# W_ih gets its own stage, an earlier load, and maxima spread over the steps of a fill tile

## The chip, the cores and the metric

The kernel runs on one core of one Trainium2 chip. A core has five engines with an instruction queue each: TensorE (PE, matrix products into PSUM), VectorE (DVE), ScalarE (ACT), GpSimd (POOL) and SyncE (SP, which here only issues DMAs). The engines run side by side and wait for each other through semaphores. The metric is the time of one execution on the device in microseconds; before the change it is 1842.02 us, the median of 3 runs (1841.2 to 1842.82).

## The reference

`x` is (16, 256, 512): 16 sequences of 256 steps. Two layers are added to it, one after the other.

```python
# layer 0
a = attention over 8 block sums of x (needs all of x)          # one row per sequence
u = layernorm(x + a @ Wo.T) * gamma + beta
g, up = mx(u) @ mx(w_gate).T, mx(u) @ mx(w_up).T               # mx: block floating point, 32 per block
x = x + mx(silu(g) * up) @ mx(w_down).T
# layer 1: a GRU over the 256 steps, then a linear layer with routed low-rank experts
gi = x @ W_ih + b_ih                                           # for all steps at once
for t in range(256):
    gh = h @ W_hh + b_hh
    r, z = sigmoid(gi_r + gh_r), sigmoid(gi_z + gh_z)
    h = (1 - z) * tanh(gi_n + r * gh_n) + z * h
x = x + hs @ W.T + bias + sum over 2 of 16 experts of share * (hs @ A_e.T) @ B_e.T
```

`W_ih` and `W_hh` are (512, 1536), and `WL` below is `W`, all `A` and the router's first matrix side by side, (512, 832).

## The kernel before, in words

The 4096 rows (16 sequences by 256 steps) are cut into 32 tiles of 128 rows, that is 8 time steps of 16 sequences. After a first stage the kernel runs as a pipeline over tiles: in pipeline tile `c`, step `s` (0 to 7) it does the layer norm and quantisation of tile c+4 (Q), the gate and up products of tile c+3 (F), the rest of the down product and `x1` of tile c+2 (E), `gi = x1 @ W_ih` of tile c+1 (I), the 8 recurrent steps of tile c (R), and the last layer of tile c-1 (L). Tiles c = -4 to -1 are the fill: only some of the parts have work. Every engine has the same two loops, `over_pieces` and then `over_tiles`, and inside a step the order on an engine is the order of the calls in its `slot`.

*First stage.* The three feed-forward weights are quantised in 24 pieces of 128 x 1024 float32. SyncE loads a piece into `wst` (two buffers), VectorE takes block maxima and scales, GpSimd scales the piece into `wy`, VectorE rounds it there with the help of `wm`, GpSimd writes the result into `wqn` (it lies in `qfT`) and raises `w_out`, TensorE turns it, ScalarE keeps it in `wq`. Pipeline tile -4 is woven into the second half of it, and SyncE loads the four chunks of `W_hh` (768 KB each) there into `wih[:, 0]` to `wih[:, 3]` (L365). The buffers `wy` and one `wm` are parts of `gi`, which is not otherwise used before tile -1.

*The weights of the GRU.* TensorE multiplies in float16, so each float32 weight is stored as two float16 parts, a high and a low one, after scaling by a power of two that follows from the largest weight. In tile -3 this is done for `W_hh`: VectorE takes the maxima of the four chunks in step 0 (L669) and that of `h`, TensorE turns the two columns into a row (L1269), VectorE computes the scale in step 1 (`scales_in_row`), TensorE spreads it (L1274), ScalarE keeps it (step 2), and in steps 3 to 6 ScalarE writes a high part (L448) and VectorE the low one (L696), one chunk a step. In tile -2 the same is done for `W_ih` and `WL`: the four maxima of `W_ih` (L633), the maximum over them (L636) and that of `WL` (L638) all in step 0, the scale in step 1, the parts of `W_ih` in steps 3 to 6 (L453, L655), and those of `WL` in tile 0.

*Where `W_ih` lies before.* The tile `wih` has five chunks of 1536 float32. `W_ih` chunk k is loaded into `wih[:, k + 1]` (L370), and its two float16 parts are written into `wih[:, k]`. So a load has to wait until the low parts of `W_hh` chunks up to k+1 are made (`whh_lo`), and the high part of chunk k has to wait for the low part of chunk k-1 (`wih_lo`). `WL` is loaded just ahead of it (L367), `bt` (the experts' `B`) behind it (L371). SyncE comes to these in tile -3, step 6 of its own order.

*Around the maxima.* VectorE's order inside a step is: `others(place 0)` (in even steps `inter`, the product of gate and up, and `fam`, its block maxima; in odd steps `f8` and the clip `f8c`), places 1 and 2 (the scales `fe`, `finv`; the norm; `qam`), then `gru_weights` or `input_weights`, then place 3 (`q8` in step 4, its clip `q8c` in step 5). GpSimd multiplies the clipped tiles by their scales (`qf` L976 in odd steps, `qx` L1007 in step 6), adds the attention row (`xs` L969, step 0) and applies gamma and beta (`xg` L986, L988, step 2).

Of the kernel before, what the change touches and what calls it, by code (L numbers as in the profile page):

```python
# [28 lines left out]
ALU = mybir.AluOpType  # L29
ACT = mybir.ActivationFunctionType  # L30
AX_X = mybir.AxisListType.X
# [41 lines left out]
def wait(engine, sem, value):  # L73

    if value > 0:
        engine.wait_ge(sem, value)
# [11 lines left out]
def build(nc, x_steps, h0, ident, pick, block_mask, iota, rms_w, query, WkT, WoT, gamma, beta,  # L88
          ffn_w, W_ih, W_hh, b_ih, b_hh, WL, bias, rb1, rw2T, rb2, gates, BT, x1_dram, out):
    with ExitStack() as ctx:  # L90
        def sb(name, shape, dt=F32):
            return ctx.enter_context(nc.sbuf_tensor(name, shape, dt))
# [17 lines left out]

        wih, wl = sb("wih", [P, KD + 1, GATES]), sb("wl", [P, KD + 1, D + ROUTE])
        wih_parts, wl_parts = (w[:, :, :].bitcast(F16) for w in (wih, wl))
        whh = sb("whh", [P, KD, 2, GATES], F16)
        wq = sb("wq", [P, PIECES, PIECE], BF16)
        bt = sb("bt", [P, XA // P, D])
        proj = sb("proj", [P, D])
        gamma_b, beta_b, bias_b = sb("gamma_b", [P, D]), sb("beta_b", [P, D]), sb("bias_b", [P, D])
        b_i, b_h = sb("b_i", [P, 3 * KD]), sb("b_h", [P, 3 * KD])  # L120
# [56 lines left out]
        wxaT = sb("wxaT", [P, XA // P, P])  # L177


        wst = [sb("wst0", [P, PIECE]), sg_gs[:, 0:PIECE]]  # L180
        qfT_flat = qfT[:, :, :].rearrange("p k n -> p (k n)")
        wy = [gi[:, u * PIECE:(u + 1) * PIECE] for u in range(2)]
        wm = [gi[:, 2 * PIECE:3 * PIECE], sb("wm1", [P, PIECE])[:, :]]
        wqn = [qfT_flat[:, u * PIECE:(u + 1) * PIECE] for u in range(2)]
        wam, we, wnew, wsc, winv = ([sb(f"{x}{u}", [P, PIECE // MXB]) for u in range(2)]
                                    for x in ("wam", "we", "wnew", "wsc", "winv"))
# [132 lines left out]
        @block.sync  # L319
        def _(sp):  # L320

            def piece(turn, u):
                wait(sp, w_y, count_piece(turn, u, -1))
                at = (turn * 2 + u) * P
                sp.dma_start(wst[u][:, :], ffn_w[at:at + P, :]).then_inc(w_loaded[u], 16)

            def loads(c):
                Q, F, E, I, R, L = stages(c)
                if L:
                    wait(sp, x1b_done, count(c - 1, 1))  # L330
                    sp.wait_ge(x1_stored, count(c, 1) * 16)
                    sp.dma_start(x1_in[:, :], rows(x1_dram, c - 1)).then_inc(x1in_loaded, 16)
                if E:
                    wait(sp, x1_done, count(c + 2, 1))
                    sp.dma_start(xres[:, :], rows(x_steps, c + 2)).then_inc(xres_loaded, 16)

            def load_x_in(q):
                wait(sp, xs_done, count(q, 1))
                sp.dma_start(xin[:, :], rows(x_steps, q)).then_inc(xin_loaded, 16)

            def stores(c):
                Q, F, E, I, R, L = stages(c)
                if E:
                    sp.wait_ge(x1_done, count(c + 2, 1, 1))
                    sp.dma_start(rows(x1_dram, c + 2), x1[:, :]).then_inc(x1_stored, 16)
                if L:
                    sp.wait_ge(y_ok, count(c - 1, 1, 1))
                    sp.dma_start(rows(out, c - 1), y[:, :]).then_inc(y_stored, 16)

            def rows(dram, t):  # L350
                return dram[t * P:(t + 1) * P, :]

            def slot(c, s):
                if s == 0:
                    loads(c)
                    if c == -4:
                        load_x_in(0)
                if s == 4 and c + 5 < TILES:
                    load_x_in(c + 5)
                if c == -4:  # L360
                    if s == 3:
                        sp.wait_ge(at_act, 7)
                        sp.dma_start(h[:, :], h0).then_inc(h0_loaded, 16)
                    if 3 <= s < 3 + KD:
                        sp.dma_start(wih[:, s - 3, :], W_hh[:, s - 3, :]).then_inc(whh_loaded, 16)  # L365
                if c == -3 and s == STEPS - 2:
                    sp.dma_start(wl[:, 1:KD + 1, :], WL).then_inc(wl_loaded, 16)  # L367
                    for k in range(KD):
                        sp.wait_ge(whh_lo, min(k + 2, KD))
                        sp.dma_start(wih[:, k + 1, :], W_ih[:, k, :]).then_inc(wih_loaded, 16)  # L370
                    sp.dma_start(bt[:, :, :], BT).then_inc(bt_loaded, 16)  # L371
                if s == STEPS - 1:
                    stores(c)

            over_pieces(piece, nothing, nothing, slot)
            over_tiles(slot)
            sp.wait_ge(y_stored, 16 * TILES)
            sp.wait_ge(x1_stored, 16 * TILES)
# [3 lines left out]
        def _(act):  # L382
# [54 lines left out]
            def weights(c, s):  # L437

                if c in (-3, -2) and s == 2:
                    act.wait_ge(scale_mm, c + 4)  # L440
                    if c == -3:
                        nc.scalar.activation(scale_half[:, :], ps_route[:, 0:4], ACT.Copy, scale=0.5)
                    nc.scalar.activation((scale if c == -3 else scale_l)[:, :], ps_route[:, 0:4],
                                         ACT.Copy).then_inc(scale_kept, 1)
                if c == -3 and 3 <= s < 3 + KD:
                    k = s - 3
                    act.wait_ge(scale_kept, 1)
                    nc.scalar.activation(whh[:, k, 0, :], wih[:, k, :], ACT.Copy, scale=S_W).then_inc(whh_hi, 1)  # L448
                if c == -2 and 3 <= s < 3 + KD:
                    k = s - 3  # L450
                    act.wait_ge(scale_kept, 2)
                    wait(act, wih_lo, k)
                    nc.scalar.activation(wih_parts[:, k, 0:GATES], wih[:, k + 1, :], ACT.Copy,  # L453
                                         scale=S_I).then_inc(wih_hi, 1)
                if c == 0 and s < KD:
                    wait(act, wl_lo, s)
                    nc.scalar.activation(wl_parts[:, s, 0:D + ROUTE], wl[:, s + 1, :], ACT.Copy,
                                         scale=S_L).then_inc(wl_hi, 1)
# [76 lines left out]
        def _(dve):  # L535
# [91 lines left out]
            def input_weights(c, s):  # L627

                at = 2 * KD + 9
                if (c, s) == (-2, 0):  # L630
                    for k in range(KD):
                        dve.wait_ge(wih_loaded, 16 * KD)
                        v.tensor_reduce(chunk_max[:, k:k + 1], wih[:, k + 1, :], AX_X, ALU.max,  # L633
                                        apply_absolute_value=True).then_inc(most_dve, 1)
                    dve.wait_ge(most_dve, at)
                    v.reduce_max(most[:, 0:1], chunk_max[:, :], AX_X).then_inc(most_dve, 1)  # L636
                    dve.wait_ge(wl_loaded, 16)
                    v.tensor_reduce(most[:, 1:2], wl[:, 1:KD + 1, :].rearrange("p k n -> p (k n)"), AX_X, ALU.max,  # L638
                                    apply_absolute_value=True).then_inc(most_dve, 1)
                if (c, s) == (-2, 1):  # L640
                    dve.wait_ge(most_mm, 2)
                    scales_in_row(s, at + 2, least_l, scale_row_l)
                    v.tensor_tensor(product[:, 0:1], scale_row_l[:, 1:2], scale_row[:, 1:2], ALU.mult)\
                        .then_inc(most_dve, 1)
                    v.tensor_copy(product[:, 1:2], scale_row_l[:, 0:1]).then_inc(most_dve, 1)
                    dve.wait_ge(most_dve, at + 9)
                    v.reciprocal(scale_row_l[:, 2:4], product[:, :]).then_inc(most_dve, 1)
                    dve.wait_ge(most_dve, at + 10)
                    v.tensor_tensor(scale_row_l[:, 3:4], scale_row_l[:, 3:4], scale_row[:, 2:3], ALU.mult)\
                        .then_inc(most_dve, 1)  # L650
                if c == -2 and 3 <= s < 3 + KD:
                    k = s - 3
                    dve.wait_ge(scale_kept, 2)
                    dve.wait_ge(wih_hi, k + 1)
                    v.scalar_tensor_tensor(wih_parts[:, k, GATES:2 * GATES], wih[:, k + 1, :], S_I,  # L655
                                           wih_parts[:, k, 0:GATES], ALU.mult, ALU.subtract).then_inc(wih_lo, 1)
                if c == 0 and s < KD:
                    dve.wait_ge(wl_hi, s + 1)
                    n = D + ROUTE
                    v.scalar_tensor_tensor(wl_parts[:, s, n:2 * n], wl[:, s + 1, :], S_L, wl_parts[:, s, 0:n],  # L660
                                           ALU.mult, ALU.subtract).then_inc(wl_lo, 1)
# [242 lines left out]
            def slot(c, s):  # L904
# [10 lines left out]
                    beside(2)  # L915
                if c == -3:
                    gru_weights(s)
                if c in (-2, 0):
                    input_weights(c, s)
                beside(3)  # L920

# [432 lines left out]
```

## Time and profile before

| what | us |
|---|---|
| median of 3 runs (lowest, highest) | 1842.02 (1841.2, 1842.82) |
| the profiled execution's own time | 1841.74 |
| its span, first to last instruction | 1839.9 |
| TensorE matmul busy | 1609.0 (87%) |
| VectorE busy | 1511.1 (82%) |
| ScalarE busy | 661.5 (36%) |
| GpSimd busy | 511.7 (28%) |
| first stage and fill, up to the first store of `x1` | 281.65 |

The span is what the trace covers; the execution's own time is 1.84 us more. Busy times are sums over the span and overlap between engines. The mean granted clock of TensorE is 0.935 of full speed.

### The profile page before, as it was taken

To read this page: it belongs to the slowest core of one execution; us is meant where nothing else is said; L and a number is where in the kernel's file an instruction comes from. 1 tells how busy PE (TensorE), PEld (TensorE's weight loads), DVE (VectorE), ACT (ScalarE), POOL (GpSimd) and SP (SyncE) were. 2 spreads that over 40 slices of the span, in tenths; PEclk is the share of its full clock that TensorE was granted. 3 is DMA by queue.
4 is the path that set the end of the run, shared out by engine and by line. 5 is a ranking of instruction groups with operands and counts; after the bars stand their busy time and mean duration, and the time that the engine had idled before them with its cause. 6 is when DMAs were issued, how large, how long until landed. Compare 5 with 4: busy or idle time off the path is not lost.

```text
span 1839.9 us, 76467 instructions
## 1 busy us (share of the span) xinstructions
PE 1609.0 (87%) x32972; PEld 1252.7 (68%) x32972; DVE 1511.1 (82%) x5651; ACT 661.5 (36%) x1712; POOL 511.7 (28%) x571
## 2 busy tenths in 40 slices
PE   5422246899999999999999999999999999999986
PEld 2211114788777777877777777787777877778874
DVE  8999988888888888888888888888888888887654
ACT  1111123444443434344343444434434344334331
POOL 4445423222222222222222222222222222221001
PEclk8755568999999999999999999999999999999997
DMA  6413121000100010000000100000000000000000
GB/s 250 162 63 132 54 92 32 29 9 32 31 32 32 32 32 32 32 32 32 32 26 31 32 32 31 32 32 32 32 32 32 32 31 32 26 26 24 22 15 19
DMA packets 35411, 80.12 MB, mean 44 GB/s; under 512 B 4865, under 2 KB 5249, under 8 KB 34689
## 3 DMA queue, kind: packets, MB, share of 16 engines
q1 hardware_dynamic: 28080, 63.09, 9.8%
q10 hardware_dynamic: 6992, 12.13, 1.9%
q8 instruction: 260, 4.26, 1.0%
q14 instruction: 79, 0.64, 0.1%
HBM read 58.43 MB, written 16.78 MB: 41 GB/s over the span
## 4 chain that ended last, share of the span: by engine, by line
PE 72%; DVE 23%; issue 2%; ACT 1%; DMA 1%; POOL 0%; DVEq 0%; ACTq 0%; SPq 0%; POOLq 0%
PE ps_rn L1254 22%; PE ps_gi L1148 11%; PE ps_z L1254 9%; PE ps_gate_up L1087 6%; PE ps_down L1105 6%; PE ps_base L1157 4%; PE ps_gate_up L1081 4%; PE ps_base L1201 3%; PE ps_route L1157 3%; DVE gi L567 2%; DVE gi L564 1%; DVE wam L541 1%; DVE gi L569 1%; DVE wm L564 1%; DVE fe L766 1%
## 5 line engine op out<-in xcount | busy, mean ns | idle before, releaser
L1254 PE MATMUL ps_rn<-hT,whh 128*128 128x32 f16 x16320 | 449.0, 176 | 37.1 <-DVE hT L704 37.0
L1254 PEld LDWEIGHTS ps_rn<-hT,whh 128*128 128x128 f16 x16320 | 434.9, 96 | 63.6 <-DVE hT L704 56.2
L976 POOL TENSOR_TENSOR qf<-f8c,fe 128x512 bf16<-128x512 bf16 x128 | 135.6, 1059 | 902.5 <-DVE f8c L783 885.8
L1148 PE MATMUL ps_gi<-x1T,wih 128*128 128x128 f16 x4608 | 288.6, 219 | 1.2 <-ACT gi L512 1.2
L1148 PEld LDWEIGHTS ps_gi<-x1T,wih 128*128 128x128 f16 x4608 | 270.3, 98 | 25.7 <-issue 1.7
L521 ACT ACTIVATE r_tanh<-r_pre,scale_half 128x64 f32<-128x64 f32 x256 | 89.0, 348 | 452.1 <-DVE r_pre L724 452.1
L1254 PE MATMUL ps_z<-hT,whh 128*128 128x32 f16 x8160 | 243.3, 176 | 0.0
L1254 PEld LDWEIGHTS ps_z<-hT,whh 128*128 128x128 f16 x8160 | 222.7, 96 | 0.0
L512 ACT ACTIVATE gi<-ps_gi,b_i,scale_x 128x128 f32<-128x128 f32 x384 | 144.4, 456 | 200.7 <-PE ps_gi L1148 200.7
L718 DVE TENSOR_TENSOR r_half<-ps_rn,gi 128x64 f32<-128x64 f32 x256 | 56.6, 221 | 143.8 <-PE ps_rn L1254 143.7
L1081 PE MATMUL ps_gate_up<-wq,qxT 128*128 128x512 bf16 x512 | 136.0, 389 | 13.3 <-DVE inter L798 13.3
L523 ACT ACTIVATE z_tanh<-z_pre,scale_half 128x64 f32<-128x64 f32 x256 | 89.0, 348 | 161.3 <-DVE z_pre L734 161.3
L1087 PE MATMUL ps_gate_up<-wq,qxT 128*128 128x512 bf16 x512 | 138.2, 394 | 2.1 <-ACT sg_gs L472 2.1
L1105 PE MATMUL ps_down<-wq,qfT 128*128 128x512 bf16 x512 | 133.3, 383 | 0.0
L1157 PE MATMUL ps_base<-wl,hT 128*128 128x512 f16 x384 | 97.1, 391 | 0.0
L525 ACT ACTIVATE n<-n_pre,scale_half 128x64 f32<-128x64 f32 x256 | 89.0, 348 | 12.3 <-DVE n_pre L741 1.0
L798 DVE TENSOR_TENSOR inter<-ps_gate_up,sg_gs 128x512 f32<-128x512 f32 x128 | 87.3, 682 | 7.2 <-PE ps_gate_up L1087 7.0
L759 DVE TENSOR_REDUCE fam<-inter 128x16 f32<-128x512 f32 x128 | 87.8, 686 | 4.4
L472 ACT ACTIVATE sg_gs<-ps_gate_up 128x512 f32<-128x512 f32 x128 | 74.1, 579 | 42.8 <-PE ps_gate_up L1081 42.8
L777 DVE SCALAR_TENSOR_TENSOR f<-inter,finv 128x512 fp8e4<-128x512 f32 x128 | 87.6, 684 | 0.0
L1087 PEld LDWEIGHTS ps_gate_up<-wq,qxT 128*128 128x128 bf16 x512 | 43.1, 99 | 59.9 <-issue 27.5
L1105 PEld LDWEIGHTS ps_down<-wq,qfT 128*128 128x128 bf16 x512 | 48.4, 99 | 49.5 <-issue 4.1
(200 smaller groups left out, 2680.2 us busy)
## 6 DMA issues: line engine op xcount, KB each, us to landing
wih<-in_x_steps ACTq DMA_DIRECT2D x32, 256.0 KB, 5.3
xin<-in_x_steps SPq DMA_DIRECT2D x32, 256.0 KB, 3.5
xres<-in_x_steps SPq DMA_DIRECT2D x32, 256.0 KB, 3.1
x_dram<-x SPq DMA_DIRECT2D x32, 256.0 KB, 2.2
x_in<-x_dram SPq DMA_DIRECT2D x32, 256.0 KB, 2.7
out_rows<-y SPq DMA_DIRECT2D x32, 256.0 KB, 2.1
wst<-in_ffn_w SPq DMA_DIRECT2D x12, 512.0 KB, 3.2
sg_gs<-in_ffn_w SPq DMA_DIRECT2D x12, 512.0 KB, 3.3
```

Source lines behind the costliest of these rows:

```text
L512: last = nc.scalar.activation(gi_gate(i, g)[:, k, :], ps_gi[:, k * P:(k + 1) * P], ACT.Identity, bias=b_i[:, g * KD + k:g * KD + k + 1], s ...
L521: nc.scalar.activation(r_tanh[:, :], r_pre[:, :], ACT.Tanh, scale=HALF_S_INV).then_inc(r_ok, 1)
L523: nc.scalar.activation(z_tanh[:, :], z_pre[:, :], ACT.Tanh, scale=HALF_S_INV).then_inc(z_ok, 1)
L525: nc.scalar.activation(n[:, :], n_pre[:, :], ACT.Tanh, scale=HALF_S_INV).then_inc(n_ok, 1)
L759: v.tensor_reduce(am[:, :], blocked(src[:, :]), AX_X, ALU.max, apply_absolute_value=True).then_inc(small, 1)
L976: g.tensor_tensor(blocked(qf[:, :]), blocked(f8c[:, :]), spread(fe16[:, :]), ALU.mult).then_inc(qf_done, 1)
L1081: last = mm(ps_gate[:, :], qxT[:, k, :], w_ffn(0, n, k), start=k == 0, stop=k == KD - 1)
L1087: last = mm(ps_up[:, :], qxT[:, k, :], w_ffn(8, n, k), start=k == 0, stop=k == KD - 1)
L1105: last = mm(ps_down[:, :], qfT[:, i, :], w_down(i), start=i == 0, stop=i == NF * KD - 1)
L1148: last = mm(ps_gi[:, j * P:(j + 1) * P], wih_parts[:, k, at:at + P], x1T[:, x, k, :], start=k + w + x == 0, stop=k == KD - 1 and w == 1)
L1157: last = mm(out, hT[l % 2][:, 2 * k + x, :], wl_parts[:, k, begin:begin + n], start=k + w + x == 0, stop=stop and w == 1)
L1254: last = mm(ps[:, (at + j) * 2 * B:(at + j + 1) * 2 * B], whh[:, k, u, gate * D + j * P:gate * D + (j + 1) * P], hx(t)[:, 2 * k:2 * k + 2, ...
```

## The change

The diff does four things. `wih` loses its fifth chunk and now holds the float16 parts alone once `W_hh` is done. A new tile `stage` of 2 x 1536 float32 takes over what were `wst0`, `wm1` and `bt`, and `W_ih` is loaded in float32 into the two halves of `gi` and the two halves of `stage`. Those are free once the last piece is quantised, so the four loads are issued in SyncE's order at tile -3, step 0, after `w_out` has reached 24; `WL` follows them, and `bt` comes in tile -1 after the last low part of `W_ih`, since it lies in `stage`. And the maxima are taken in tile -3: one chunk of `W_ih` in each of steps 2 to 5, the maximum over them in step 6, that of `WL` in step 7, each at the end of `gru_weights`'s place in its step. ScalarE's high parts wait for all low parts of `W_hh` instead of the low part of the chunk before.

```diff
-        wih, wl = sb("wih", [P, KD + 1, GATES]), sb("wl", [P, KD + 1, D + ROUTE])
+        wih, wl = sb("wih", [P, KD, GATES]), sb("wl", [P, KD + 1, D + ROUTE])
...
-        bt = sb("bt", [P, XA // P, D])
+        stage = sb("stage", [P, 2 * GATES])
+        bt = stage[:, 2 * PIECE:3 * PIECE].rearrange("p (m n) -> p m n", m=XA // P)
...
-        wst = [sb("wst0", [P, PIECE]), sg_gs[:, 0:PIECE]]
+        wst = [stage[:, 0:PIECE], sg_gs[:, 0:PIECE]]
+        wih_staged = [x[:, u * GATES:(u + 1) * GATES] for x in (gi, stage) for u in range(2)]
...
-        wm = [gi[:, 2 * PIECE:3 * PIECE], sb("wm1", [P, PIECE])[:, :]]
+        wm = [gi[:, 2 * PIECE:3 * PIECE], stage[:, PIECE:2 * PIECE]]
...
-                if c == -3 and s == STEPS - 2:
+                if (c, s) == (-3, 0):
+                    sp.wait_ge(w_out, PIECES)
+                    for k in range(KD):
+                        sp.dma_start(wih_staged[k], W_ih[:, k, :]).then_inc(wih_loaded, 16)
                     sp.dma_start(wl[:, 1:KD + 1, :], WL).then_inc(wl_loaded, 16)
-                    for k in range(KD):
-                        sp.wait_ge(whh_lo, min(k + 2, KD))
-                        sp.dma_start(wih[:, k + 1, :], W_ih[:, k, :]).then_inc(wih_loaded, 16)
+                if (c, s) == (-1, 0):
+                    sp.wait_ge(wih_lo, KD)
                     sp.dma_start(bt[:, :, :], BT).then_inc(bt_loaded, 16)
...
                     act.wait_ge(scale_kept, 2)
-                    wait(act, wih_lo, k)
-                    nc.scalar.activation(wih_parts[:, k, 0:GATES], wih[:, k + 1, :], ACT.Copy,
+                    act.wait_ge(whh_lo, KD)
+                    nc.scalar.activation(wih_parts[:, k, 0:GATES], wih_staged[k], ACT.Copy,
                                          scale=S_I).then_inc(wih_hi, 1)
...
-                if (c, s) == (-2, 0):
-                    for k in range(KD):
+                if c == -3 and 2 <= s < 2 + KD:
+                    k = s - 2
+                    if k == 0:
+                        dve.wait_ge(most_mm, 1)
                         dve.wait_ge(wih_loaded, 16 * KD)
-                        v.tensor_reduce(chunk_max[:, k:k + 1], wih[:, k + 1, :], AX_X, ALU.max,
-                                        apply_absolute_value=True).then_inc(most_dve, 1)
+                    v.tensor_reduce(chunk_max[:, k:k + 1], wih_staged[k], AX_X, ALU.max,
+                                    apply_absolute_value=True).then_inc(most_dve, 1)
+                if (c, s) == (-3, 6):
                     dve.wait_ge(most_dve, at)
                     v.reduce_max(most[:, 0:1], chunk_max[:, :], AX_X).then_inc(most_dve, 1)
+                if (c, s) == (-3, 7):
                     dve.wait_ge(wl_loaded, 16)
                     v.tensor_reduce(most[:, 1:2], wl[:, 1:KD + 1, :].rearrange("p k n -> p (k n)"), AX_X, ALU.max,
                                     apply_absolute_value=True).then_inc(most_dve, 1)
...
-                    v.scalar_tensor_tensor(wih_parts[:, k, GATES:2 * GATES], wih[:, k + 1, :], S_I,
+                    v.scalar_tensor_tensor(wih_parts[:, k, GATES:2 * GATES], wih_staged[k], S_I,
                                            wih_parts[:, k, 0:GATES], ALU.mult, ALU.subtract).then_inc(wih_lo, 1)
...
-                if c in (-2, 0):
+                if c in (-3, -2, 0):
                     input_weights(c, s)
```

## Rows read from the trace of the kernel before

**Rows 1.** The page, the chain that ended last: shares of the span by engine.

```profile
PE 72%; DVE 23%; issue 2%; ACT 1%; DMA 1%; POOL 0%; DVEq 0%; ACTq 0%; SPq 0%; POOLq 0%
```

**Rows 2.** Timeline of SyncE, stores of `x1`: start, duration, queue, line, operation.

```profile
441.64 0.33 SPq L345 DMA_DIRECT2D x_dram<-x  x1
...
1583.31 0.33 SPq L345 DMA_DIRECT2D x_dram<-x  x1
```

**Rows 3.** Busy time by stretches; x counts instructions, PEclk is the granted clock.

```profile
core 0: us, PE busy (x) PEld busy (x) DVE busy (x) ACT busy (x) POOL busy (x), PEclk, DMA share, GB/s
...
226.40:251.50 25.10, 14.23 (x45) 4.92 (x44) 24.14 (x42) 9.21 (x10) 9.97 (x7) 0.63 0.31 98
251.50:254.00 2.50, 0.00 (x0) 0.00 (x0) 0.00 (x1) 0.00 (x0) 0.00 (x0) 1.00 1.00 410
254.00:264.40 10.40, 0.00 (x0) 0.00 (x0) 10.37 (x7) 0.00 (x0) 0.00 (x0) 0.56 0.18 70
264.40:271.60 7.20, 5.75 (x19) 2.52 (x20) 4.19 (x15) 1.26 (x3) 1.84 (x3) 0.50 0.00 0
```

**Rows 4.** Timeline of VectorE; in brackets the idle time before and its releaser.

```profile
254.00 6.73 DVE L633 TENSOR_REDUCE chunk_max<-wih 128x1 f32<-128x1536 f32 x4 [2.50 <-DMA wih<-in_W_ih]
...
260.84 3.61 DVE L638 TENSOR_REDUCE most<-wl 128x1 f32<-128x3328 f32 x1
...
271.59 0.69 DVE L798 TENSOR_TENSOR inter<-ps_gate_up,sg_gs 128x512 f32<-128x512 f32 x1 [2.63 <-PE ps_gate_up L1087]
```

**Rows 5.** Timelines of GpSimd (the last piece) and SyncE (the loads of `W_ih`).

```profile
214.01 1.91 POOL L959 TENSOR_TENSOR qfT<-gi,wsc 128x1024 bf16<-128x1024 f32 x1 [3.15 <-DVE gi L569]
...
239.54 8.99 SPq L370 DMA_DIRECT2D wih<-in_W_ih  x4
```

**Rows 6.** DMA issues of 205 to 260 us: count, KB each, median us to landing.

```profile
wih<-in_W_ih SPq DMA_DIRECT2D x4, 768.0 KB, 4.3
wl<-in_WL SPq DMA_DIRECT2D x1, 1664.0 KB, 6.8
```

**Rows 7.** Timelines of VectorE and GpSimd, 229 to 269 us, the instructions named.

```profile
229.78 0.69 DVE L777 SCALAR_TENSOR_TENSOR f<-inter,finv 128x512 fp8e4<-128x512 f32 x1
229.79 1.80 POOL L988 TENSOR_TENSOR xg<-xg,beta_b 128x512 f32<-128x512 f32 x1
230.51 1.37 DVE L783 TENSOR_SCALAR f8c<-f 128x512 bf16<-128x512 fp8e4 x1
...
241.33 2.55 POOL L976 TENSOR_TENSOR qf<-f8c,fe 128x512 bf16<-128x512 bf16 x1 [8.32 <-DVE f8c L783]
242.90 1.27 DVE L783 TENSOR_SCALAR q8c<-q 128x512 bf16<-128x512 fp8e4 x1
...
249.68 0.69 DVE L759 TENSOR_REDUCE fam<-inter 128x16 f32<-128x512 f32 x1
249.92 1.26 POOL L969 TENSOR_TENSOR xs<-xin,proj 128x512 f32<-128x512 f32 x1
250.41 0.81 DVE L766 TENSOR_SCALAR fe<-fam 128x16 f32<-128x16 f32 x1
...
267.91 1.05 POOL L976 TENSOR_TENSOR qf<-f8c,fe 128x512 bf16<-128x512 bf16 x1 [16.73 <-PE ps_turn L1096]
267.92 1.04 DVE L649 TENSOR_TENSOR scale_row_l<-scale_row_l,scale_row 1x1 f32<-1x1 f32 x1
```

**Rows 8.** Waits of 214 to 270 and 196 to 300: us in total, times, longest.

```profile
DVE inter L798 <- PE ps_gate_up L1087: 2.9, 1, 2.9
...
ACT wih L453 <- DVE wih L655: 7.2, 3, 3.5
```

**Rows 9.** Three lines of VectorE over the span: ns min/median/max, first and last start.

```profile
L783 DVE TENSOR_SCALAR f8c<-f x128: 426/427/1373, 230.5 to 1706.0; 128x512 bf16<-128x512 fp8e4 x128
...
L766 DVE TENSOR_SCALAR fe<-fam x128: 151/167/932, 228.3 to 1702.7; 128x16 f32<-128x16 f32 x128
...
L759 DVE TENSOR_REDUCE fam<-inter x128: 686/686/689, 227.2 to 1701.5; 128x16 f32<-128x512 f32 x128
```

## The prediction

> **What bounds the kernel now.** I read the page's chain that ended last first [rows 1]: TensorE has 72% of it and VectorE 23%, so by stage now the one and now the other sets the pace. Next came the stores of `x1` in order of time [rows 2]: from that of tile 4 to that of tile 28 one follows another every (1583.31 - 441.64) / 24 = 47.57 us. Nothing that the diff touches is in use in that train, so what the fill ahead of it gains or loses moves the whole train and the end by as much. The question is what happens between the last piece of the first stage (about 216 us) and the start of the train.
>
> The table by stretches [rows 3] cuts that fill. In 226.4 to 251.5, most of fill tile -3, VectorE is busy 24.14 of 25.10 us: it is the bound. In 251.5 to 254.0 no engine has any work, and the DMA engines are 1.00 busy at 410 GB/s. In 254.0 to 264.4 VectorE alone works, 10.37 of 10.40. VectorE's instructions in order of time [rows 4] say what these are: a wait of 2.50 us for `W_ih`, then its four maxima (6.73 us together), a small one over those, and the maximum of `wl` (3.61). After them VectorE waits 2.63 us for TensorE at the `inter` of step (-2,2), as TensorE's `up` stands behind the scale of `W_ih`.
>
> **The change, part by part.** *The load.* Before, SyncE issues the four loads of `W_ih` from 239.54 on, over 8.99 us [rows 5], each held by a low part of `W_hh`, since they share one buffer. After, the last piece holds them: GpSimd's last `qfT` starts at 214.01 and takes 1.91 [rows 5], so the first issue is due at 216.0. One such load of 768 KB (0.79 MB) lands in 4.3 us by the median, the 1664 KB (1.70 MB) of `wl` in 6.8 [rows 6]: 0.92 MB more for 2.5 us, 367 GB/s. The last of four lands at 216.0 + 4.3 + 3 x 0.79/0.367 = 226.7. If the queue served all four and `wl` together (4.85 MB), it would be 216.0 + 6.8 + 3.15/0.367 = 231.4. VectorE comes to the first maximum at 229.8: it stands behind the scales of step 2, where the `f8` of 229.78 stands now [rows 7]. So I take no wait, and keep a wait of 1.6 us as the other end. The wait in rows 4 goes: **-2.50**.
>
> *What is queued behind the new waits.* SyncE's wait for the last piece holds the four loads, `wl` (read at 260.84 now, near 254 after) and the `xin` of tile 2, which GpSimd's `xs` of 249.92 reads [rows 7]. All are issued within some 3 us of 216.0, 30 us before they are read: nothing. SyncE's wait at (-1,0) for the low parts of `W_ih` holds `bt`, first read in tile 1, and the `xin` of tile 4, read a tile later: nothing. VectorE's two waits at (-3,2) are the load above and one that step 1 has already waited for. ScalarE's new wait, for all low parts of `W_hh`, stands a tile behind the last of them: nothing. ScalarE's old wait, for VectorE's `wih_lo`, goes: 7.2 us in three [rows 8]. But VectorE then still makes the low parts in its own order, and never waited for ScalarE's high parts there: nothing gained.
>
> *The maxima.* The same six instructions run on the same engine, 6.73 + 3.61 us and the small one, now inside tile -3, where VectorE is the bound. Their cost is moved and not hidden: **0**. It would be hidden where VectorE waits anyway, and in this whole stretch it waits for TensorE once, the 2.9 us ahead of the first `inter` [rows 8], which comes before them. No other engine comes late by them: each step that takes a maximum gives TensorE and ScalarE 1.7 us more (6.73/4).
>
> *What the maxima separate.* Four instructions of VectorE last far longer than their like, and each lies beside one of GpSimd [rows 7, 9]. The `f8c` of (-3,3) takes 1.37 us, with a median of 0.427 for its line; it starts at 230.51, in GpSimd's `xg`, which ends at 229.79 + 1.80 = 231.59. The `q8c` of (-3,5), of the same form, takes 1.27 at 242.90; `qf` runs until 241.33 + 2.55 = 243.88. The `fe` of (-2,0) takes 0.81 at 250.41, median 0.167; `xs` runs until 251.18. The last of the scale row takes 1.04 at 267.92, for one element; `qf` runs from 267.91 for 1.05. A reduction shows nothing of this: the `fam` of 249.68 has `xs` beside it from 249.92 on and takes 0.69, and of the 128 `fam` none took over 0.689.
>
> Now put the maxima between. The first (229.8 to 231.5) takes the place beside `xg`, which without `f8` beside it needs some 1.3 and ends near 231.1; `f8c` comes near 232.2, with GpSimd free: 1.37 - 0.43 = **-0.94**. The fourth comes between the `whh` of (-3,5) and `q8c`. `qf`, which now outlasts that `whh` by 0.9 us, ends under the maximum: 1.27 - 0.43 = **-0.84**. The maximum of `wl` comes between the last `f8c` of tile -3 and the `inter` of (-2,0); `qf` (1.05) and `xs` (1.26) end under its 3.61: 0.81 - 0.17 = **-0.64**. The scale row still meets a `qf`, but earlier in itself: that `qf` waits for TensorE's turn, which I put at 261.0, and the row's second instruction comes at 261.7, so 0.35 of waiting stays of 0.9: **-0.5**. Bounds of the four together: nothing, if each stall goes over to the next instruction of its kind, and 0.94 + 0.84 + 0.64 + 0.9 = 3.3. Below nothing lies a maximum that GpSimd does hold, 1.3 for a whole `xg`; the `fam` speaks against it. I take 2.9, near the upper end, as I followed each place through the instructions that surround it.
>
> The Trainium skill's "SBUF — State Buffer", section "Who interferes with whom", says that VectorE and GpSimd share one pair of ports, that whoever finds it taken stands still until the other is done, and that on trn2 `tensor_reduce` never needs it. By it the moved maxima hold nobody and are held by nobody, and the sum stands; by the opposite rule, that every instruction of VectorE is held, the first maximum would lose 1.3 and the sum be that much smaller. The `fam` of rows 7 agrees with the page.
>
> Sum: -2.50 - 0.94 - 0.84 - 0.64 - 0.5 = **-5.4 us**, complete when TensorE has the scale of `W_ih`. The wait of 2.63 stays, as it is behind that scale. From (-2,2) on every engine has the same work in the same order, and shifts. The profiled execution took 1841.74 (span 1839.9): 1836.3 against it. The median of the three runs shown lies 0.28 above it, so half of that on top: **1836.4**, and for this forecast alone 1834.5 to 1838.0.
>
> **Rivals.** *Only the wait goes*: the four stalls move to neighbours. 1842.0 - 2.5 = 1839.5. For it: `b_i` (-3,3) and other short instructions stand where a stall can land. Against it: in three of four places the maximum is longer than what is left of GpSimd's work.
>
> *Nothing reaches the end*: a wait for TensorE opens between (-3,4) and (-2,2) and takes the gain back. 1842.0. For it: TensorE's granted clock in these stretches is 0.63 and 0.50 [rows 3], the latter being the 1.2 GHz level. Against it: in rows 8 VectorE waits for TensorE only ahead of the first `inter`, and TensorE gets 1.7 us more in every step concerned.
>
> *The load comes late, and the kernel is slower.* Place: the first maximum at (-3,2), which waits for all four loads at once, with all of VectorE's work behind it. Price: the landing less 229.8. It decides from a landing at 235.2 (229.8 + 5.4), and is slower by over 0.2% from 239. With 2.2 us for what a load takes beyond its bytes (4.3 - 0.79/0.367), that is a rate under 3.15 / (235.2 - 218.2) = 185 GB/s. At that rate, with the engines' time split over all 4.85 MB, the landing is 218.2 + 26.2 = 244.4, the wait 14.6, and the kernel takes 1842.0 - 5.4 + 14.6 = 1851. For it: it is the only place where one wait holds the bounding engine. Against it: 410 GB/s in rows 3 when nothing else held the loads back.
>
> *The clock helps.* TensorE idles through two rows of rows 3, 12.9 us, and then runs at 0.50. If the shorter pause left it at the 2.4 GHz level, its 5.75 busy us of the next row would halve; about half of them (the scale products and `up`) lie on VectorE's way: 1836.4 - 1.4 = 1835.0. Against it: in tile -3 the same matmuls are spread over more time.
>
> **Chances.** The forecast 0.58, only the wait 0.22, nothing 0.08, the late load 0.06, the clock 0.06. Less than 0.2% (3.7 us) can't be told from no change here, so faster means under 1838.3. The forecast and the clock rival are faster but for 0.06 at their upper edge, and of only-the-wait a sixth is: faster 0.62, the same 0.31, slower 0.07. The range, 1834.2 to 1840.4, leaves out the late load, most of "nothing" and a little below.
>
> **What would show it.** Right: no wait at the first maximum; `W_ih` landed by about 227; no stretch without work ahead of (-2,0); `f8c` (-3,3) and `q8c` (-3,5) near 0.43 and `fe` (-2,0) near 0.17; the `inter` of (-2,2) near 266.2 and not 271.59; a period of 47.57 as before. Wrong: a DMA wait at (-3,2), a wait of VectorE for TensorE at (-3,4), (-3,6) or (-2,0), equal stalls at other short instructions, or an early `inter` of (-2,2) with an end that isn't.

## The result and the profile after

The changed kernel takes 1835.78 us (median of 8, 1833.53 to 1838.0) against 1841.63 (median of 8) before: a ratio of 0.9971, with a 95% interval of 0.9961 to 0.9982. That is 5.85 us less, a small gain that is clear of its uncertainty. The profiled execution has a span of 1835.2 and a time of its own of 1837.82, one of the longer of the eight.

The fill by stretches, with the columns of [rows 3]: from the `inter` of (-3,2) to the maximum of `wl`, that maximum, and from there to the `inter` of (-2,2); last the first steps of tile -1. (The maximum of `wl` now stands ahead of the `inter` of (-2,0), so the first cut is not quite that of before.)

```profile
core 0: us, PE busy (x) PEld busy (x) DVE busy (x) ACT busy (x) POOL busy (x), PEclk, DMA share, GB/s
...
226.60:253.80 27.20, 12.10 (x36) 4.13 (x37) 26.48 (x43) 8.62 (x9) 7.17 (x5) 0.63 0.15 61
253.80:257.30 3.50, 2.34 (x10) 0.82 (x7) 3.50 (x2) 0.60 (x1) 2.27 (x2) 0.72 0.01 1
257.30:265.50 8.20, 4.33 (x19) 2.11 (x20) 5.09 (x20) 1.26 (x3) 1.83 (x3) 0.82 0.12 33
...
292.00:298.00 6.00, 5.27 (x29) 3.04 (x28) 3.51 (x10) 1.68 (x3) 1.84 (x3) 0.61 0.06 22
```

The 2.50 us in which no engine worked and the 10.40 in which VectorE worked alone are gone. Fill tile -3 is longer for the four maxima, and beside the maximum of `wl` (253.8 to 257.3) TensorE and GpSimd now work too. In the last line, the first steps of tile -1, TensorE is at 0.61 of full clock; the same steps before (298.1 to 304.1 there) had 1.00. More on that below.

VectorE and GpSimd in order of time, the lines that answer to [rows 4, 7]:

```profile
229.93 1.74 DVE L639 TENSOR_REDUCE chunk_max<-gi 128x1 f32<-128x1536 f32 x1
229.98 1.26 POOL L996 TENSOR_TENSOR xg<-xg,beta_b 128x512 f32<-128x512 f32 x1
232.30 0.43 DVE L791 TENSOR_SCALAR f8c<-f 128x512 bf16<-128x512 fp8e4 x1
...
245.48 2.55 POOL L984 TENSOR_TENSOR qf<-f8c,fe 128x512 bf16<-128x512 bf16 x1 [11.63 <-DVE f8c L791]
247.05 1.75 DVE L639 TENSOR_REDUCE chunk_max<-stage 128x1 f32<-128x1536 f32 x1
248.71 0.42 DVE L791 TENSOR_SCALAR q8c<-q 128x512 bf16<-128x512 fp8e4 x1
...
253.78 3.61 DVE L646 TENSOR_REDUCE most<-wl 128x1 f32<-128x3328 f32 x1
254.95 1.27 POOL L977 TENSOR_TENSOR xs<-xin,proj 128x512 f32<-128x512 f32 x1
258.74 0.17 DVE L774 TENSOR_SCALAR fe<-fam 128x16 f32<-128x16 f32 x1
...
260.46 1.05 POOL L984 TENSOR_TENSOR qf<-f8c,fe 128x512 bf16<-128x512 bf16 x1 [4.25 <-DVE f8c L791]
262.72 0.15 DVE L657 TENSOR_TENSOR scale_row_l<-scale_row_l,scale_row 1x1 f32<-1x1 f32 x1
265.49 0.69 DVE L806 TENSOR_TENSOR inter<-ps_gate_up,sg_gs 128x512 f32<-128x512 f32 x1 [2.63 <-PE ps_gate_up L1095]
```

The first maximum has no wait ahead of it. `xg` takes 1.26 beside it, not 1.80, and the maximum keeps its 1.74. The clips `f8c` and `q8c` take 0.43 and 0.42, `fe` 0.17, the last of the scale row 0.15. `qf` still lasts 2.55, and now ends (248.03) under a maximum. The `inter` of (-2,2) starts at 265.49 and not at 271.59, with the same 2.63 ahead of it.

SyncE's loads and two stores of the train, as in [rows 5, 2]:

```profile
216.14 0.80 SPq L371 DMA_DIRECT2D gi<-in_W_ih  x2
216.98 1.13 SPq L371 DMA_DIRECT2D stage<-in_W_ih  x2
...
438.53 0.33 SPq L347 DMA_DIRECT2D x_dram<-x  x1
...
1580.00 0.33 SPq L347 DMA_DIRECT2D x_dram<-x  x1
```

The train's period is (1580.00 - 438.53) / 24 = 47.56 us, as before.

### The profile page after: what moved, and what is told of

Same layout as the page of the kernel before. It is cut to its first block, busy times and chain, and to the rows that moved or that the text cites. A ratio compares the mean times of both kernels' runs of the same rounds, so it can differ in the third digit from the quotient of the medians.

```text
span 1835.2 us, 76469 instructions
## 1 busy us (share of the span) xinstructions
PE 1610.1 (88%) x32972; PEld 1253.7 (68%) x32972; DVE 1507.2 (82%) x5651; ACT 661.3 (36%) x1712; POOL 511.2 (28%) x571
## 4 chain that ended last, share of the span: by engine, by line
PE 74%; DVE 22%; issue 3%; ACT 1%; POOL 0%; DMA 0%; DVEq 0%; ACTq 0%; POOLq 0%
PE ps_rn L1262 22%; PE ps_gi L1156 11%; PE ps_z L1262 10%; PE ps_gate_up L1095 6%; PE ps_down L1113 6%; PE ps_base L1165 4%; PE ps_gate_up L1089 4%; PE ps_base L1209 3%; PE ps_route L1165 3%; DVE gi L571 2%; DVE gi L568 1%; DVE wam L545 1%; DVE gi L573 1%; DVE stage L568 1%; DVE fe L774 1%
```

## The experiments

### The early load alone

```diff
-                if c == -3 and 2 <= s < 2 + KD:
-                    k = s - 2
-                    if k == 0:
-                        dve.wait_ge(most_mm, 1)
+                if (c, s) == (-2, 0):
+                    for k in range(KD):
                         dve.wait_ge(wih_loaded, 16 * KD)
...
-                if (c, s) == (-3, 6):
+                        v.tensor_reduce(chunk_max[:, k:k + 1], wih_staged[k], AX_X, ALU.max,
...
-                if (c, s) == (-3, 7):
```

> The new stage and the early load stay, the six maxima go back into one block at step (-2,0), as before the change. Theory A (the gain is the wait plus four stalls of VectorE beside GpSimd, which the spread maxima separate): the wait for W_ih is gone, the stalls are back (f8c of (-3,3) 1.37 us, q8c of (-3,5) 1.27, fe of (-2,0) 0.81, last of the scale row 1.04), the inter of (-2,2) starts near 269.2 (271.6 + 0.1 - 2.5), and the time is near 1841.6 - 2.5 = 1839. Theory B (the early load alone is the gain, the rest is chance): the inter near 265.5 and a time near 1835.8.

Measured: 1840.14 us against 1841.47, a ratio of 0.9988 (0.9978 to 0.9998). VectorE in order of time:

```profile
230.60 1.37 DVE L787 TENSOR_SCALAR f8c<-f 128x512 bf16<-128x512 fp8e4 x1
...
242.98 1.27 DVE L787 TENSOR_SCALAR q8c<-q 128x512 bf16<-128x512 fp8e4 x1
...
249.48 0.69 DVE L802 TENSOR_TENSOR inter<-ps_gate_up,sg_gs 128x512 f32<-128x512 f32 x1 [0.56 <-PE ps_gate_up L1091]
...
250.93 0.38 DVE L770 TENSOR_SCALAR fe<-fam 128x16 f32<-128x16 f32 x1
...
251.50 3.41 DVE L637 TENSOR_REDUCE chunk_max<-gi 128x1 f32<-128x1536 f32 x2
...
265.41 1.05 DVE L653 TENSOR_TENSOR scale_row_l<-scale_row_l,scale_row 1x1 f32<-1x1 f32 x1
...
269.08 0.69 DVE L802 TENSOR_TENSOR inter<-ps_gate_up,sg_gs 128x512 f32<-128x512 f32 x1 [2.62 <-PE ps_gate_up L1091]
```

No wait stands ahead of the maxima at 251.50, and three of the stalls are back in full. The fourth, `fe`, is back at 0.38, as a wait of 0.56 for TensorE stands ahead of the `inter` two places before it and GpSimd's `xs` has nearly ended by then. From the `inter` of (-3,2) to that of (-2,2) it is 269.08 - 226.60 = 42.48 us, against 45.08 before and 38.80 after the change. So in these profiles the early load is worth 2.6 of the 6.28 us of this stretch, and where the maxima stand is worth the other 3.7. Theory B falls. By the medians the early load gains less than that, 1.3 us (1841.47 - 1840.14), where 2.5 were expected. Its profile has the longest tile -1 of all (32.44 us between the first two stores of `x1`, see below), which would explain it, but that is one execution of ten.

### The load late on purpose

```diff
                     sp.wait_ge(w_out, PIECES)
+                    sp.wait_ge(gs_done, 2)
                     for k in range(KD):
```

> As the changed kernel, but the loads of W_ih and WL wait for the second gate silu of tile 0 besides, which ends near 230.0: the load is late on purpose, by about 14 us. Theory A: VectorE waits at its first maximum for the landing near 240 to 241, about 10.5 us, with everything behind it; the inter of (-2,2) starts near 275.8 and the time is near 1835.8 + 10 = 1846, slower than before. Rival (other work fills the wait, or the first maximum is not on the path): under 1841.

Measured: 1846.99 against 1841.47, a ratio of 1.0024 (1.0013 to 1.0034): slower. SyncE and VectorE:

```profile
229.87 0.80 SPq L372 DMA_DIRECT2D gi<-in_W_ih  x2
...
239.95 1.75 DVE L640 TENSOR_REDUCE chunk_max<-gi 128x1 f32<-128x1536 f32 x1 [10.13 <-DMA stage<-in_W_ih]
...
274.83 0.69 DVE L807 TENSOR_TENSOR inter<-ps_gate_up,sg_gs 128x512 f32<-128x512 f32 x1 [1.93 <-PE ps_gate_up L1096]
```

The first maximum waits 10.13 us, and nothing fills them. The `inter` came 1.0 ahead of the expected 275.8, as its own wait for TensorE is 1.93 and not 2.63. The wait also gives the length of the four loads: 239.95 - 229.87 = 10.08 us from the first issue to the last landing. The loads take as long in the changed kernel (median from issue to landing 5.2 us for the two into `gi` and 8.1 for the two into `stage`; here 5.1 and 8.0), so an estimate of the landing there is 216.14 + 10.08 = 226.2, 3.7 us ahead of the first maximum. By this estimate a load that is later by up to 3.7 us costs nothing, and one that is later by some 10 us (3.7 + 6.28) takes the whole gain back.

### The four maxima in one block

```diff
-                if c == -3 and 2 <= s < 2 + KD:
-                    k = s - 2
...
+                if (c, s) == (-3, 2):
+                    dve.wait_ge(most_mm, 1)
+                    dve.wait_ge(wih_loaded, 16 * KD)
+                    for k in range(KD):
+                        v.tensor_reduce(chunk_max[:, k:k + 1], wih_staged[k], AX_X, ALU.max,
...
```

> All four maxima of W_ih in step (-3,2), the other two where the change has them. Theory A: the block lies beside xg, so f8c of (-3,3) stays at 0.43; nothing lies between whh of (-3,5) and q8c any more, so that q8c is back at about 1.27; fe of (-2,0) stays at 0.17. The inter of (-2,2) starts near 265.5 + 0.85 = 266.3. Rival (it is the spreading over steps as such): two or more stalls are back and the inter starts after 267.

Measured: 1836.09 us in a single run. VectorE and GpSimd:

```profile
236.31 0.43 DVE L790 TENSOR_SCALAR f8c<-f 128x512 bf16<-128x512 fp8e4 x1
...
246.19 2.62 POOL L983 TENSOR_TENSOR qf<-f8c,fe 128x512 bf16<-128x512 bf16 x1 [8.32 <-DVE f8c L790]
247.82 1.27 DVE L790 TENSOR_SCALAR q8c<-q 128x512 bf16<-128x512 fp8e4 x1
...
258.70 0.18 DVE L773 TENSOR_SCALAR fe<-fam 128x16 f32<-128x16 f32 x1
...
265.46 0.69 DVE L805 TENSOR_TENSOR inter<-ps_gate_up,sg_gs 128x512 f32<-128x512 f32 x1 [2.63 <-PE ps_gate_up L1094]
```

`q8c` is back at 1.27 and alone; the others stay short. In this execution the `inter` of (-3,2) came at 225.72, with a shorter wait for TensorE, so the starts don't compare, but the distance does: 265.46 - 225.72 = 39.74, which is 0.94 more than 38.80, where 0.85 was expected. It is not spreading as such that gains, but one maximum in each place where an instruction would meet GpSimd's.

### A copy beside `xg`

```diff
                         dve.wait_ge(wih_loaded, 16 * KD)
+                        v.tensor_scalar(scratch[:, :], wih_staged[0], 1.0, None, ALU.mult)
```

> As the changed kernel, with one more instruction ahead of the first maximum: a tensor_scalar that copies 128x1536 float32 into a tile that nobody reads. A tensor_scalar of 128x1024 takes 0.68 us in the trace, so this one about 1.0 alone. Theory A (an instruction of this kind and GpSimd's xg exclude each other, a reduction and xg do not): either the copy lasts well over 1.0 (to the end of xg, 1.3) or xg lasts over 2.0 instead of 1.26, while the reduction behind it keeps its 1.74. Rival (VectorE's reductions were only lucky in their place; any pair can overlap): copy 1.0 and xg 1.26 side by side.

Measured: 1840.09 us in a single run. VectorE and GpSimd:

```profile
229.76 0.95 DVE L640 TENSOR_SCALAR scratch<-gi 128x1536 f32<-128x1536 f32 x1
229.82 2.02 POOL L998 TENSOR_TENSOR xg<-xg,beta_b 128x512 f32<-128x512 f32 x1
...
230.63 1.74 DVE L641 TENSOR_REDUCE chunk_max<-gi 128x1 f32<-128x1536 f32 x1
```

The copy came 0.06 us ahead of `xg` and takes its 0.95; `xg` ends at 231.84, which is 230.71, where the copy ends, and some 1.1 more. So `xg` stood still under the copy, and ran on beside the reduction that follows. The rival falls. This is what the Trainium skill's "SBUF — State Buffer" says in "Who interferes with whom": of VectorE's kinds some take a pair of ports that GpSimd needs, and a `tensor_reduce` on trn2 doesn't. The 2.02 and 1.74 agree with it. The time of 1840.09 is that of one execution and no price of the copy: its first store of `x1` (276.33) is 0.77 us later than in the changed kernel's first profile, the next is as far from it (31.05), and 1.6 us go at one place in the train (679.05 - 629.92 = 49.13 us between two stores in place of 47.5).

### TensorE's order in the fill

```diff
-                if c in (-3, -2):
-                    weights_scales(c, s)
...
                 others(c, s, Q, F, E, I, L)
+                if c in (-3, -2):
+                    weights_scales(c, s)
```

> As the changed kernel, but in fill tiles -3 and -2 TensorE does the gate, up and down groups of a step first and the two products for the scales behind them. Theory A (the two waits of VectorE that are left in the fill, 2.94 at the inter of (-3,2) and 2.63 at that of (-2,2), are there only because up stands behind the scale product in TensorE's order): both go, the inter of (-2,2) starts near 265.5 - 5.5 = 260.0, and the time is near 1835.8 - 5.5 = 1830.3. The load of W_ih is then only just in time (landed about 226.2, first maximum at about 227.0). Rival (TensorE or ScalarE is the bound there by itself): the waits stay in half or more, 1833 to 1836.

Measured: 1831.31 against 1842.32, a ratio of 0.9940 (0.9926 to 0.9953). VectorE's waits in 214 to 270 (us in total, times, longest), and its two `inter`:

```profile
DVE inter L806 <- PE ps_gate_up L1095: 0.4, 1, 0.4
...
223.97 0.69 DVE L806 TENSOR_TENSOR inter<-ps_gate_up,sg_gs 128x512 f32<-128x512 f32 x1 [0.36 <-PE ps_gate_up L1095]
...
260.07 0.69 DVE L806 TENSOR_TENSOR inter<-ps_gate_up,sg_gs 128x512 f32<-128x512 f32 x1
```

Of 5.6 us of waiting 0.4 are left. The `inter` of (-2,2) starts at 260.07 where 260.0 was expected: 5.4 us earlier than in the changed kernel. These two waits were in the kernel before as well; the change had only moved them. By the medians it is 4.5 us under the changed kernel (1835.78 - 1831.31), 1 us less than expected.

### TensorE kept at work in tile -2

```diff
+                for _ in range({(-2, 0): 8, (-2, 2): 4, (-2, 4): 10, (-2, 6): 5}.get((c, s), 0)):
+                    mm(ps_rn[:, :], idb[:, :], w_ffn(0, 0, 0), start=True, stop=True)
```

> As the changed kernel, with 27 matmuls of 128x512 into a PSUM bank that nobody reads yet, put where TensorE waits in tile -2 (8 behind step 0, 4 behind step 2, 10 behind step 4, 5 behind step 6). Theory A (in the profiled execution of the changed kernel the first steps of tile -1 lose 2.4 us because TensorE comes out of its waits at 0.61 of full clock): the granted clock from 286 to 298 is near 1.00, the first two stores of x1 lie 28.6 to 29 us apart instead of 31.05, the up of (-2,1) takes 1.03 instead of 1.89, and the time is 1 to 3 us under the changed kernel's 1835.8. Rival (the 2.4 us have another cause, or the added matmuls are in the way): the distance stays at 31 or grows, and the time is 1835 or more.

Measured: 1832.24 against 1842.32, a ratio of 0.9948 (0.9933 to 0.9963), which just touches the changed kernel's interval. Busy time by stretches, and TensorE in order of time:

```profile
286.00:292.00 6.00, 3.96 (x27) 2.43 (x28) 3.19 (x12) 1.51 (x4) 2.27 (x2) 1.00 0.41 131
292.00:298.00 6.00, 5.62 (x67) 4.04 (x64) 5.71 (x11) 2.45 (x7) 3.87 (x5) 1.00 0.01 3
...
263.12 1.04 PE L1095 MATMUL ps_gate_up<-wq,qxT 128*128 128x512 bf16 x4
```

The granted clock is 1.00 from 286 to 298, and the `up` of (-2,1) takes 1.04 instead of 1.89. With that the `inter` of (-2,2) waits 1.57 instead of 2.63. The first two stores of `x1` lie 28.41 us apart instead of 31.05. The median is 3.5 us under the changed kernel's, where 1 to 3 were expected.

### Both, and second profiles

> The order of e5 and the added matmuls of e6 but for the first eight. If both theories hold they add, since one takes VectorE's waits away and the other TensorE's slow stretch at tile -1: near 1835.8 - 5.5 - 2 = 1828.3. If the added matmuls get in the way of the new order: 1830 or more.

The order of the fifth experiment with 19 of the added matmuls: 1829.33 against 1842.32, a ratio of 0.9928 (0.9914 to 0.9941). This is the fastest of all, 6.5 us under the changed kernel by the medians and 13 under the kernel before. It is 1.0 above the 1828.3 that was expected and under the 1830 of its rival: less than the two gains added up (4.5 + 3.5), as both take from the same wait at the `inter` of (-2,2).

> The changed kernel once more, for a second profile. Theory A: the same instructions at the same times to within 0.3 us up to the first store of x1 (275.6, apart from a constant shift); the distance of the first two stores (31.05 in the first profile, 28.59 before the change) is free to be anything from 28.5 to 32.5, as it follows where the clock falls and rises, and the rest of the span moves with it. Rival (the 2.46 us longer distance belongs to the change): 31 again.

> The kernel before the change once more, for a second profile. Theory A (the distance of the first two stores follows the clock's falls, in any of these kernels): the inter of (-2,2) at 271.6 and the first store at 281.7 again, apart from a constant shift; the distance of the first two stores anything from 28.5 to 32.5, where the first profile had 28.59. Rival (the kernel before has full clock in tile -1 by its order): 28.6 again.

The distances of the first two stores in all profiles, from SyncE's timelines, with the mean granted clock from the one store to the other:

| kernel | first store, us | distance to the second, us | clock between them |
|---|---|---|---|
| before | 281.65 | 28.59 | 0.86 |
| before, again | 280.88 | 29.83 | 0.78 |
| changed | 275.56 | 31.05 | 0.73 |
| changed, again | 275.23 | 29.85 | 0.78 |
| early load alone | 279.14 | 32.44 | 0.71 |
| late load | 284.90 | 29.93 | 0.78 |
| one block | 275.52 | 29.83 | 0.77 |
| copy | 276.33 | 31.05 | 0.73 |
| `up` first | 270.14 | 29.86 | 0.78 |
| with added matmuls | 274.33 | 28.41 | 0.97 |
| both | 270.43 | 28.41 | 0.97 |

The distance goes with the clock through all eleven, from 28.41 at 0.97 to 32.44 at 0.71, and the added matmuls, which change nothing but TensorE's work, give the shortest. The same code gives 31.05 and 29.85, and 28.59 and 29.83, so a distance does not belong to a kernel, and both rivals fall. But only one of the nine profiles without added matmuls is under 29.8, that of the kernel before. Whether the change makes the longer distances more frequent stays open, as the untraced executions don't show them. Tile -1 is not the only such place: from the third to the fourth store of `x1` the profiles take 44.88 to 46.59 us, for instance 44.88 at a granted clock of 1.00 (before, again) and 46.46 at 0.96 (changed).

The changed kernel's second profile agrees with the first up to the first store, apart from a shift of 0.3 to 0.4. That of the kernel before does not: the `inter` of (-2,2) is at 270.81 and the first store 0.8 us earlier than expected. GpSimd and VectorE show why:

```profile
268.04 1.06 POOL L976 TENSOR_TENSOR qf<-f8c,fe 128x512 bf16<-128x512 bf16 x1 [16.84 <-PE ps_turn L1096]
...
268.04 0.15 DVE L649 TENSOR_TENSOR scale_row_l<-scale_row_l,scale_row 1x1 f32<-1x1 f32 x1
```

In the first profile `qf` started 0.01 us ahead of the last instruction of the scale row, which then took 1.04 [rows 7]. Here both have the same start, and the row's takes 0.15. So this stall of 0.89 us is not in every execution of the kernel before, and from (-3,2) to (-2,2) it takes 44.29 us here (270.81 - 226.52) and not 45.08. The changed kernel's second profile has 38.83 (265.16 - 226.33).

## Why the prediction was right, and where a step missed

It forecast 1836.4 and the median is 1835.78. The sum from (-3,2) to (-2,2) was -5.4; it is -6.28 in the first profiles (38.80 - 45.08) and -5.46 in the second (38.83 - 44.29). The mechanism was right: the wait for the load and the stalls beside GpSimd are what went. That the time came out within 0.6 us is in part luck, as one term was wrong both ways (below) and the clock moves later stretches by about 1 us each from one execution to the next. Term by term, from the first profiles:

- *The wait for `W_ih`, -2.50.* Gone whole. The last load landed at about 226.2 by the second experiment's 10.08 us, where 226.7 was forecast; the first experiment has 2.6 for the early load alone.
- *The maxima cost nothing more.* Right: 10.25 us from start to start, where they took 10.37 before, in a fill tile where VectorE is busy 26.48 of 27.20.
- *The `f8c` of (-3,3), -0.94; the `q8c` of (-3,5), -0.84; the `fe` of (-2,0), -0.64.* 1.37 to 0.43, 1.27 to 0.42 and 0.81 to 0.17: right to 0.01 each. The block experiment brings back exactly the second, the early load alone all of the first and second and a part of the third.
- *The scale row, -0.5.* **This term was mis-sized**: it is 0.89 in the first profiles (1.04 to 0.15, and no other instruction of the row is held) and nothing in the second (0.15 in both). Two steps failed. I took the hold for a fixed cost of the kernel before, but there it hangs on which of two instructions with nearly the same start comes first. And I put the changed kernel's `qf` at 261.0, behind TensorE's turn, which I timed at half clock. It came at 260.46, released by VectorE's own `f8c`, and ended at 261.51, as the row's second instruction started (261.53). TensorE had the turn ready at 259.4, as its gate group took 1.02 us there. The full clock was not needed for that: in the second profile the gate group took 1.86, the turn released `qf` at 260.21, and the row lost 0.02 at most.
- The five terms make -5.8. Of the other 0.46 us, 0.20 is a gap that I had not counted (from the `f8c` at 248.41 to the `inter` behind it 0.55, with `up` ready at 248.85; to the maximum of `wl` after 0.35) and 0.12 the maxima; the rest is in gaps of under 0.1.
- *From (-2,2) on every engine only shifts.* Right for the order and for the train (47.56), not for the time that tiles -1 to 1 take: the 6.09 us by which the first store was earlier (281.65 - 275.56) were 3.63 at the second store in the first profiles, at a clock of 0.73 between them against 0.86; in the second profiles 5.65 (280.88 - 275.23) stayed 5.63. I had the clock among the rivals as a gain at (-2,2), and as a loss only ahead of it, in "nothing reaches the end". What it takes from the median, which gained 5.85, stays open.
- *The rivals.* "Only the wait" falls with the first experiment. "Nothing reaches the end" falls; a loss of that kind was seen in tile -1. "The clock helps" shows in a part: the gate group at (-2,0) takes 1.02 in the first profile and 1.86 in the second, but `up` takes 1.89 in both, and the wait ahead of the `inter` of (-2,2) stays 2.63. The late load was priced as landing less 229.8 less 5.4: for 239.95 that gives 4.8 slower, and the second experiment is 5.5 slower by medians (1846.99 - 1841.47). So the mechanism and its price were there, but the loads were early.

## What to carry to other kernels

A work item that moves takes its place in a neighbourhood: before a reduction is put anywhere, look at which instruction of VectorE runs next to one of GpSimd's and lasts several times its median, and put the reduction between them. A second profile tells which of these long instructions come back in every execution: one of four did not. An early load takes its whole wait away only if it lands ahead of its first reader, so measure once by how much it does (here by some 3.7 us). And where an engine waits behind a small product in its own order, move the product behind the work that others wait for: here that gave nearly as much again as the change (5.4 us at the `inter` of (-2,2), 4.5 by the medians).

## What the runs showed of the hardware that I had not expected

- In a stretch that feeds TensorE only now and then, its granted clock differs between executions of the same code, and the time with it: the first two stores lie 31.05 us apart at a mean of 0.73, and 29.85 at 0.78. 27 matmuls whose result nobody reads, in TensorE's pauses, bring the clock to 1.00 (2.4 GHz) from 286 to 298 and the distance to 28.41; the longest wait of VectorE for TensorE at an `inter` there is 1.6 us, against 2.6 without them.
- A GpSimd instruction that stands still keeps its early start in the trace: `xg` has 2.02 us beside the copy and 1.26 beside the reduction, so a long GpSimd row can be a short one that was held.
- Which of the two engines is held can turn on a few hundredths of a microsecond: the one-element instruction of the scale row took 1.04 us when it started 0.01 behind `qf`, and 0.15 when both had the same start.
